# Shared down products by halves, ring slots refilled at use, and reciprocal roots as one GpSimd power

### What does this kernel compute?

```python
def attn(x):                      # x = layernorm(x)
    a = tanh(x @ WA.T); b = x @ WB.T
    g = sigmoid(x @ Wg.T + bg); dx = x @ WD.T + bD
    h_t = a_t * h_(t-1) + b_t     # along the 512 tokens
    return (h @ WC.T) * g + dx * (1.0 - g)

def ffn(x):                       # x = layernorm(x)
    shared = silu(x @ shared_gate_w) * (x @ shared_up_w) @ shared_down_w
    probs = softmax(x @ router_w); p2, i2 = top_k(probs, 2)
    routed = sum(p * (silu(x @ gate_w[i]) * (x @ up_w[i])) @ down_w[i] for p, i in (p2, i2))
    return routed + shared

x = x + attn(layernorm(x)); x = x + ffn(layernorm(x))
```

### What does the change do?

- Norms: of the twelve VectorE steps one is left in place (`var_eps`, variance plus epsilon); the root is one GpSimd `pow` with -0.5 behind its sends; the twelfth step (`shift`) now stands on VectorE behind the next turn's scan and gated activation. The first two sequences keep the Newton steps.
- The shared down product of two token blocks is one group, feature half by feature half: the first half waits for the first half's low part alone.
- Ring slots are loaded again once the results of the slot's pair are computed and its targets read (`taken`), not once its scatters have landed. Between the passes all eight second rows are loaded in this way, then come one wait for all scatters of the first pass and the loads of the sums.
- Around the last turns some VectorE and GpSimd steps are put in another order, and the runs of empty matmuls (`keep_running`) get longer (3 to 7, 8 to 12).

```diff
...
@@ -374,6 +377,11 @@
                 for h in range(2):
                     sp.dma_start(ring[:, 2 * r + h, 0:D], sums[bass.ds(at[h], P), :]).then_inc(sums_in[r], W)
 
+            def taken(q):
+
+                wait_apart(sp, by_ready, q + 1)
+                wait_apart(sp, target_ready, q + 1)
+
             at = starts_of(0)
             for m in range(SLOTS):
                 wait_apart(sp, sent0[m], W * J * B // SLOTS)
@@ -390,25 +398,39 @@
                 for g in range(2):
                     at = starts_of(16 * i + 8 * g)
                     for m in range(4):
-                        wait_apart(sp, by_sent[4 * g + m], 2 * W * i)
+                        taken(8 * i + 4 * g + m - RING)
                         load_best(8 * i + 4 * g + m, 4 * g + m, at[2 * m:2 * m + 2])
-
             n = HALF // 16
             at = starts_of(P) + starts_of(P + 8)
             for m in range(RING):
+                taken(8 * n + m - RING)
+                load_second(8 * n + m, m, at[2 * m:2 * m + 2])
+
+            for m in range(RING):
                 wait_apart(sp, by_sent[m], 2 * W * n)
-                if m < RING - 1:
-                    load_second(8 * n + m, m, at[2 * m:2 * m + 2])
-            load_sums(8 * n, 0, at[0:2])
-            load_sums(8 * n + 1, 1, at[2:4])
-            load_second(8 * n + RING - 1, RING - 1, at[2 * RING - 2:2 * RING])
-            for m in range(2, RING):
+            for m in range(6):
                 load_sums(8 * n + m, m, at[2 * m:2 * m + 2])
-            with sp.Fori(n + 1, 2 * n) as i:
+            late = at[12:16]
+            at = starts_of(P + 16)
+            for m in range(4):
+                taken(8 * n + m)
+                wait_apart(sp, y_summed, m + 1)
+                load_second(8 * n + RING + m, m, at[2 * m:2 * m + 2])
+                if m < 2:
+                    load_sums(8 * n + 6 + m, 6 + m, late[2 * m:2 * m + 2])
+                else:
+                    for k in (2 * m - 4, 2 * m - 3):
+                        load_sums(8 * n + RING + k, k, at[2 * k:2 * k + 2])
+            at = starts_of(P + 24)
+            for m in range(4):
+                taken(8 * n + 4 + m)
+                load_second(8 * n + RING + 4 + m, 4 + m, at[2 * m:2 * m + 2])
+                load_sums(8 * n + RING + 4 + m, 4 + m, at[2 * m:2 * m + 2])
+            with sp.Fori(n + 2, 2 * n) as i:
                 for g in range(2):
                     at = starts_of(16 * i + 8 * g - 16 * n + P)
                     for m in range(4):
-                        wait_apart(sp, by_sent[4 * g + m], 2 * W * i)
+                        taken(8 * i + 4 * g + m - RING)
                         load_second(8 * i + 4 * g + m, 4 * g + m, at[2 * m:2 * m + 2])
                         load_sums(8 * i + 4 * g + m, 4 * g + m, at[2 * m:2 * m + 2])
             for r in range(RING):
@@ -427,12 +449,19 @@
                     last = pe.matmul(dst, lhs(a, c), rhs(b, c), start=m == 0, stop=m == len(steps) - 1)
                 return last
 
-            def shared_down_of(k, j):
-                if j == 0:
-                    pe.wait_ge(innerT_ready, 2 * k + 2)
-                at = (j % 2) * D
-                three_passes(shared_out[j // 2][:, at:at + D], lambda a, c: innerT[a][:, c, j * P:(j + 1) * P],
-                             lambda b, c: wshd[b][:, c, :]).then_inc(dn_done, 1)
+            def shared_down_of(k, g):
+
+                for c in range(KC):
+                    if g == 0:
+                        pe.wait_ge(innerT_ready, 2 * k + c + 1)
+                    for h in range(2):
+                        j = 2 * g + h
+                        for a, b in PASSES:
+                            end = pe.matmul(shared_out[g][:, h * D:(h + 1) * D], innerT[a][:, c, j * P:(j + 1) * P],
+                                            wshd[b][:, c, :], start=h == a == b == c == 0,
+                                            stop=h == 1 and c == KC - 1 and a == 1)
+                        if c == KC - 1:
+                            end.then_inc(dn_done, 1)
 
             def last_shared_down(k):
 
@@ -594,18 +623,16 @@
                     recurrent(0)
                 if tail and front:
                     shared_down_of(k - 1, 0)
-                    shared_down_of(k - 1, 1)
                 if last_back:
                     pe.wait_ge(gated_ready, 2 * B)
-                    keep_running(zv[1], 3)
+                    keep_running(zv[1], 7)
                 if back:
                     back_transposes(0)
                     back_transposes(1)
                 if last_back:
                     keep_running(zv[1], 7)
                 if tail and front:
-                    shared_down_of(k - 1, 2)
-                    shared_down_of(k - 1, 3)
+                    shared_down_of(k - 1, 1)
                 if last:
                     last_shared_down(k - 1)
                 if front:
...
@@ -650,15 +679,13 @@
                         end = pe.matmul(misc[:, 0:TOP * E], ones[:], chosen_sum[:, j].rearrange("q k e -> q (k e)"),
                                         start=j == 0, stop=j == J - 1)
                     end.then_inc(count_done, 1)
-                if back:
-                    shared_up(1)
 
             pe.wait_ge(const_ready, 1)
             front_transposes(0, 0)
             front_transposes(0, 1)
             half_steps(half)
 
-            keep_running(tr[1], 8)
+            keep_running(tr[1], 12)
             pe.wait_ge(tab_step, 18)
             for c in range(4):
                 last = pe.matmul(misc[0:1, c * P:(c + 1) * P], table_cols[:, c:c + 1], ident[:],
@@ -1235,11 +1262,15 @@
 
                 if last_back:
 
-                    all_places(k - 1, mt)
                     odds_reciprocal(k - 1)
+                    places(k - 1)
                     odds_of(k - 1)
+                    count(k - 1)
                     odds_total(k - 1)
+                    places_from_base(k - 1)
                     best_weight(k - 1, mt)
+                    places_chosen(k - 1)
+                    slots(k - 1, mt)
                     h2T_rest(0)
                     h2T_rest(1)
                     gated_inner(k - 1, 1)
@@ -1251,13 +1282,13 @@
                     below_best()
                     below_second()
                     choose()
-                    expert_lo(1)
+                    odds_reciprocal(k)
                     add_shared(0)
-                    odds_reciprocal(k)
                     odds_of(k)
                     odds_total(k)
                     best_weight(k, m)
                     add_shared(1)
+                    expert_lo(1)
                     gated_inner(k, 0)
                     all_places(k, m)
                     inner_lo(k, 0)
@@ -1281,6 +1312,12 @@
                                            ALU.mult, ALU.add).then_inc(scanned, 1)
                 if tail:
                     gated_inner(k - 1, 1)
+                if back and front:
+
+                    dve.wait_ge(xn_ready, J * (s + 2))
+                    dve.wait_ge(rstd_ready, s + 1)
+                    dve.scalar_tensor_tensor(shift[:], moments[:, p, :, 0], -1.0, rstd[:], ALU.mult,
+                                             ALU.mult).then_inc(newton, NEWTON)
                 if front:
                     dve.wait_ge(states_hi, 2 * f + 1)
                     dve.tensor_tensor(state_parts[32:32 + N, :], states[:], state_parts[0:N, :].bitcast(F32),
@@ -1364,16 +1401,12 @@
                 if back:
                     choose()
                     dve.wait_ge(h2_ready, J * k + J)
-                dve.wait_ge(xn_ready, J * (s + 3))
                 if stats_next:
                     dve.wait_ge(ln1_moments, J * (s + 3) + J)
                 dve.wait_ge(ln2_moments, J * f + J)
-                for i in range(6):
-                    next_newton(i)
+                dve.tensor_scalar(var_eps[:], moments[:, 1 - p, :, 1], EPS, None, ALU.add).then_inc(spread_ready, 1)
                 if back:
                     gated_inner(k, 0)
-                for i in range(6, NEWTON):
-                    next_newton(i)
 
                 if s in DOWN_SPLIT:
                     down_lo(DOWN_SPLIT.index(s))
...
@@ -1643,11 +1677,13 @@
                         wait_apart(pool, filled, 4 * W)
                     send_second(0)
                     send_second(1)
-                    if not last:
+                    if s < B - 2:
                         send_second(2)
                 if front:
                     x_plus_c(1)
                 if tail and not last:
+                    if s >= B - 2:
+                        send_second(2)
                     send_second(3)
                 if last_back:
                     odds_from_tanh()
@@ -1655,15 +1691,25 @@
                     wait_apart(pool, shared_added, 2 * k - 1)
                     send_best(0)
                     send_best(1)
+                    if s == B - 2:
+                        odds_from_tanh()
```

(20 more changed lines are left out.)

### What did one profiled run look like?

How to read it: one execution, slowest core, us unless ns; L and a number is a source line. 1 busy time by engine, 2 the same in 40 slices (tenths; PEclk the granted TensorE clock), 3 DMA queues, 4 the chain that set the end, 5 groups by cost and what they waited for, 6 DMA issues and landing times.

```text
span 656.9 us, 16214 instructions
## 1 busy us (share of the span) xinstructions
PE 592.8 (90%) x4306; PEld 534.2 (81%) x4307; DVE 536.4 (82%) x1614; ACT 334.2 (51%) x668; POOL 374.7 (57%) x498
## 2 busy tenths in 40 slices
PE   1689999999999999999998989899999967999992
PEld 1678888888888888888886849899999967998991
DVE  8769999999999999999988787677777855787872
ACT  5456457655755576556655405344444423444440
POOL 3311664456445744575457644577777645767775
PEclk9989999999999999999999999899999988999997
DMA  7932532454143312620222265777888485888870
GB/s 240 360 87 81 178 117 87 153 178 141 65 158 124 127 53 90 249 98 33 77 87 99 105 229 190 228 228 247 253 263 256 114 247 160 266 247 269 273 218 11
DMA packets 77967, 109.82 MB, mean 167 GB/s; under 512 B 11511, under 2 KB 54829, under 8 KB 77910
## 3 DMA queue, kind: packets, MB, share of 16 engines
q1 hardware_dynamic: 62038, 66.91, 34.3%
q0 software_dynamic: 15872, 42.24, 17.0%
HBM read 58.43 MB, written 54.85 MB: 172 GB/s over the span
## 4 chain that ended last, share of the span: by engine, by line
DVE 31%; issue 25%; POOL 12%; DMA 10%; PE 9%; ACT 7%; SPq 3%; POOLq 1%; DVEq 0%; ACTq 0%
PE zv L427 4%; POOL second_rows L1599 3%; DMA ring<-best_rows 3%; POOL out L1685 3%; DMA sums<-y,target 3%; DVE states L1280 3%; DVE act_s L1108 3%; POOL sums L1685 2%; DVE raw L1099 2%; DVE ring L1092 2%; POOL x_c L1595 2%; PE tr L421 2%; DVE innerT L1189 2%; DMA ring<-second_rows 2%; ACT ring L761 2%
## 5 line engine op out<-in xcount | busy, mean ns | idle before, releaser
L427 PE MATMUL zv<-w_hi,bx 128*128 x640 | 142.1, 307 | 0.7 <-DVE bx L1462 0.7
L491 PE MATMUL zv<-wgd,xT 128*128 128x256 f32 x768 | 105.4, 293 | 0.8 <-DVE gate_t L1082 0.8
L1685 POOL DMA_INDIRECT sums<-y,target x80 | 78.7, 984 | 43.8 <-issue 21.9
L1685 POOL DMA_INDIRECT out<-y,target x80 | 79.1, 988 | 41.0 <-issue 19.4
L427 PEld LDWEIGHTS zv<-w_hi,bx 128*128 128x128 f32 x640 | 100.1, 195 | 0.9 <-issue 0.9
L491 PEld LDWEIGHTS zv<-wgd,xT 128*128 128x128 f32 x768 | 99.3, 194 | 1.9 <-DVE gate_t L1082 1.0
L1599 POOL DMA_INDIRECT second_rows<-ring x64 | 73.2, 1143 | 29.9 <-issue 17.6
L961 ACT ACTIVATE bx<-tr 128x512 fp32r<-128x512 f32 x79 | 47.3, 599 | 75.9 <-PE tr L421 75.0
L421 PE MATMUL tr<-ident,ring 128*128 128x128 f32 x448 | 68.2, 281 | 19.0 <-DMA ring<-second_rows 11.2
L1462 DVE TENSOR_TENSOR bx<-tr,bx 128x512 fp32r<-128x512 f32 x80 | 55.3, 691 | 28.3 <-ACT bx L961 27.8
L1605 POOL DMA_INDIRECT best_rows<-ring,slot x64 | 61.6, 963 | 21.0 <-issue 15.9
(11 more groups left out here) (226 smaller groups left out, 1430.9 us busy)
## 6 DMA issues: line engine op xcount, KB each, us to landing
ring<-best_rows SPq DMA_DIRECT2D x80, 258.0 KB
ring<-second_rows SPq DMA_DIRECT2D x80, 130.0 KB
ring<-sums SPq DMA_DIRECT2D x80, 128.0 KB
xs<-in_x SPq DMA_DIRECT2D x16, 512.0 KB, 3.9
best_rows<-fill_rows SPq DMA_DIRECT2D x2, 2064.0 KB, 16.2
second_rows<-fill_rows SPq DMA_DIRECT2D x2, 1040.0 KB, 11.9
raw_w<-in_gate_w SPq DMA_DIRECT2D x16, 128.0 KB
raw_w<-in_up_w SPq DMA_DIRECT2D x16, 128.0 KB
```

The lines of the kernel that those rows point to most:

```text
L427: last = pe.matmul(dst, lhs(a, c), rhs(b, c), start=m == 0, stop=m == len(steps) - 1)
L491: end = pe.matmul(two[:, h], xT[a][:, c, rows], wgd[b][:, c, at:at + D], start=at > 0 and h == 0 and (a, b, c) == (0, 0, 0), stop=at == 0 ...
L1685: pool.indirect_dma_start(out=rows, out_offset=bass.IndirectOffsetOnAxis(ap=target[:, r, h:h + 1], axis=0), in_=y[:, r, h, :], in_offset=N ...
```

### How long did it take before?

| | |
|---|---|
| median of 3 runs | 658.23 us (656.69 to 658.93) |
| profiled execution | 658.62 us, span 656.9 us |
| TensorE busy | 592.8 us, 90% |
| VectorE busy | 536.4 us, 82% |
| ScalarE busy | 334.2 us, 51% |
| GpSimd busy | 374.7 us, 57% |
| mean DMA rate | 167 GB/s |

### What was expected?

Part one was taken as bound by two cycles of nearly one length, TensorE's and VectorE's, part two by TensorE's waits for rows. 658 less 10 (part one) less 12 (part two) gave 636 us, likely within 626 to 649.

### Faster or slower?

Run time went down by 4.1%.

The changed kernel took 630.44 us (median of 9, 628.99 to 633.53) against 657.46 us before (median of 10): ratio 0.9593, 95% interval 0.9573 to 0.9613, that is 27 us less. The profiled execution of the changed kernel has a span of 629.1 us.

What follows compares the result with a forecast made beforehand.

Steps and rivals of the forecast that it cites:

- Part one: Turns ahead of the starts: states and `innerT` about 1 us sooner, 0.7 us a turn, 10 us over 14 or 15 turns.
- the Newton steps of VectorE delay the low part of `innerT`: Part one: Newton steps, 1.1 us between `var_eps` and `act_s`, set that part; TensorE waits 0.58 us a turn for it.
- the marked wait of 0.58 us: Part one: TensorE's one gap in each turn, for the low part of `innerT`; 8.0 us over 14 turns.
- TensorE alone bounds the turn: Part one: with states and `innerT` about 1 us sooner, only TensorE sets the turn, about 20.9 us against 21.6.
- The halves: Part one: down products start one low part earlier, a help within the 0.7 us a turn; no size of their own.
- Part two: TensorE's waits, 11.2 us for second rows and 6.2 for best rows, mostly removed by refilling slots before scatters land; 12 us off.
- the clock's part: Part two: gain from the clock, 0.81 and 0.83 between the passes, counted within the 12 us; no size of its own.
- above all between the passes: Part two: where early refill should remove most waiting; TensorE was busy 4.04 and 7.12 of 10 us there.
- a DMA share near 0.87 limits what more can come: Part two: the DMA share was taken as the limit on gain beyond the 12 us.
- The rival that the forecast named: Part one: GpSimd power late, `shift` holds VectorE ahead of the states; 3 us, 14 times, about 678 us; slower 0.06.
- The last turns and the longer empty matmuls: End of part one: the changes to the last turns and longer empty matmuls come to nothing.

### Why was the prediction right, and which of its terms was too small?

**The total.** Forecast were 636 us (626 to 649) and a faster kernel; measured were 630.44 us, 27 us less than before where 22 was forecast. The main cause is the refill of the ring: with the new loads of the ring alone the kernel fell from 656.8 to 641.0 us (ratio 0.978), and with the GpSimd power and the moved shift alone to 647.7 us (0.987). The two nearly add: 15.7 and 9.1 us make 24.8, of about 27; the down products by halves show 1 to 2 us of the rest in the early turns (below).

**Part one: 10 us forecast, 9.1 measured, by two errors that cancel, which is luck.** The 9.1 us come from one trace before and one after, up to the table of starts. Two more traces with the same part one as the changed kernel were 1.8 and 1.7 us shorter (the table is ready at 371.3 and 371.4 against 373.1 us), so the gain lies between 9 and 11 us. The forecast read that the Newton steps of VectorE delay the low part of `innerT`, so that TensorE has a gap in every turn. That holds: the opening product of a turn and the down product came from 8.03 us apart (204.57 and 212.60) to 7.03 (202.43 and 209.46). But the turn fell from 21.6 to 20.48 us, not to the forecast 20.9: the sum took little more than the marked wait of 0.58 us, while the states were also late (their product began 0.43 us after the one ahead of it, later 0.19), and TensorE got back the whole 1.1 us. On the other side the step "TensorE alone bounds the turn" failed in three turns. There the reciprocal of the odds stands ahead of the scan in VectorE's list and needs a GpSimd step that the change puts behind the power: VectorE waited 7.1 us for it in the three turns, which took 21.5 to 21.8 us, 0.3 to 0.5 us more than before where the middle turns took 1.1 less. With that step put ahead of the power in those turns they took 20.48 us, 3.4 us less for the three together. The forecast priced the work taken off VectorE and not what waits behind the work put on GpSimd.

**The halves.** The forecast named them as a help. Put alone into the kernel before they showed no gain (657.38 us, ratio 1.0006, interval 0.998 to 1.003): the wait for `innerT` went and a wait for the state parts came, since both hang on the same list of VectorE. With the power in place the low part is in time without them in the middle turns, but not in the early ones: with the halves undone in the changed kernel four early turns waited 2.1 us for it, one of them took 22.8 in place of 21.8 us, and the last turn opened 1.4 to 2.0 us later. The kernel took 634.15 us, 2.4 to 3.7 more than two timings with them. The rest of that difference lay in the second pass of its trace, at a granted clock of 0.83 from 515 to 525 us; kernels that have the halves showed the same, so it does not belong to them.

**Part two: 12 us forecast, 15.7 measured by the new ring loads alone and 18.7 between the trace before and the trace after; this is the term that was too small.** From the table of starts to the end, three traces with the old loads took 274.8, 272.7 and 271.6 us, six with the new ones 256.0 to 258.6: 15.7 us between the means, so the 18.7 of this pair of traces is the upper end. The forecast took 12 of the 17.4 us that TensorE waited for loads, the clock's part with it. In the pair the waits alone fell by 13.9 us, to 3.5. What such a wait drags with it came on top: TensorE's busy time from the starts to the last result fell from 242.95 us (131.97 in the first pass, 16.84 between the passes and 94.14 in the second) to 233.74 for the same matmuls, 9.2 us; 13.9 and 9.2 less the 4.8 us of the tail make 18.3, of 18.7. About half of those 9.2 us is the clock. Before, the granted clock was 0.92 from 400 to 420 us and 0.81 to 0.85 from 530 to 560 us; it was 1.00 in the stretches that answer to them. Those are means of the two levels, 1.2 and 2.4 GHz, in stretches in which TensorE had stood idle. The first matmuls after the longest wait, and the same group once the clock was back (kernel before):

```profile
539.07 1.11 PE L421 MATMUL tr<-ident,ring 128*128 128x128 f32 x4 [5.42 <-DMA ring<-second_rows]
539.84 0.78 PE L427 MATMUL zv<-w_hi,bx 128*128 x2
...
544.02 0.48 PE L427 MATMUL zv<-w_hi,bx 128*128 x2
```

TensorE was busy 10.7 us at the lower level in part two. The same run of matmuls took 3.13 us there (from 553.42) and 1.73 at the upper one (from 557.65), so an estimated 4.8 us of the 9.2 are the clock's; the other 4.4 were not traced to a cause. The Trainium skill, "TensorE: Matmul & The Clock Gate", section "What's actually happening", says that throttling is the default and activity releases it; by that rule the gaps cost twice, and the trace agrees: 0.81 where TensorE was busy 4.04 of 10 us, 1.00 where it was busy all the time. Not every gap does it: the changed kernel kept 1.00 from 510 to 520 us, busy 7.32 of 10, and another execution with the same part two showed 0.83 from 515 to 525.

By place the gain of the pair is 9.9 us in the first pass, 6.2 between the passes, and 7.4 in the second pass, less 4.8 in the tail. The forecast expected it "above all between the passes"; most of it lies in the loops. With the two loops waiting for landed scatters again, and only the order between the passes new, the first pass was 6.4 us longer and the whole kernel 8 to 11 us slower (639.48 us, ratio 0.976 against 0.959 and 0.962 in two timings of the change).

**Why a slot is free so much earlier.** Before, SyncE waited for a scatter that starts after the result is made, costs GpSimd about 1 us for each of its two halves, and then lands; landings of the first pass's scatters on the chain of waits took 4.16, 4.81, 4.33, 4.54 and 2.64 us. The results and the targets are all that is read from the slot, so the load need not wait for any of that. The Trainium skill, "DMA: Bandwidth & Descriptors", section "Anatomy of one DMA — SWDGE (gpsimd) path", puts most of a DMA's fixed cost of about 2.0 us on the receipt of the write, not on its setup; no run here shows that split. By its formula, 2.0 us plus the bytes by 436 GB/s, a scatter of 128 KB would be an estimated 2.3 us; the trace comes near that once (2.64 us) and shows nearly twice as much in the other four. What makes the difference was not tested.

**That a DMA share near 0.87 limits what more can come was wrong.** After the change the share was 0.91 at 400 to 420 us and 0.95 at 520 to 530 us, with 289 GB/s, and TensorE did not wait. From the last sums to the last result TensorE is busy 92.09 of 93.6 us, so the results come at its pace. The end of the kernel is now set by GpSimd, which sends for long stretches without a wait for anyone else (its timeline in the changed kernel, two of forty pairs):

```profile
564.19 1.00 POOL L1731 DMA_INDIRECT out<-y,target  x1 [0.16 <-POOL target L1721]
565.49 0.99 POOL L1731 DMA_INDIRECT out<-y,target  x1 [0.30 <-issue]
566.48 0.23 POOL L1721 TENSOR_TENSOR target<-ring,repeats 128x2 int32<-128x2 int32 x1
566.86 1.00 POOL L1731 DMA_INDIRECT out<-y,target  x1 [0.16 <-POOL target L1721]
568.17 0.99 POOL L1731 DMA_INDIRECT out<-y,target  x1 [0.30 <-issue]
```

A pair costs it 2.67 us here, and its first scatter of the pass waits for the first sums, 7.9 us behind the first result, as before:

```profile
510.84 1.00 POOL L1731 DMA_INDIRECT out<-y,target  x1 [6.54 <-DVE y L1526]
```

Before, results came so slowly that GpSimd caught up: its last scatter started 5.5 us behind the last result. Now results come in 109.7 us and its scatters take 112.1, so the last one starts 10.3 us behind the last result (622.9 against 612.6 us). That is the 4.8 us that the tail gave back. With the two loops put back the tail was 11.9 us again.

**The rival that the forecast named was near.** Slower had 0.06, by a power that comes late, at 678 us. The power takes 1.69 us and is ready 0.3 us before VectorE asks. Made twice, it held VectorE 1.38 us in the turn read; the middle turns were 21.6 us as before, the early ones up to 24.3, and the kernel took 650.27 us, about 19 us more than with one power. No row ahead of the change had its price.

**The last turns and the longer empty matmuls** were forecast to come to nothing. From the last turn's opening product to the starts it takes 47.7 us before and 47.8 after. With the norms alone, without the reordering, it was 46.6; but three other traces of kernels with the reordering show 46.6 to 46.7 as well, so the traces show neither a cost nor a gain. A wait of TensorE for `innerT` (1.3 us) and one for `chosen_sum` (0.8 us) in the last turns stand in the changed kernel's trace and not in that of the norms alone. It was not run by itself.

### What carries over to other kernels?

Free a buffer at its last read, not when the transfer of what was made from it has landed; what that is worth is the wait plus the slower work behind it, part of it by the clock; here 15.7 us where 12 were forecast. When work moves to a less busy engine, read that engine's list for what stands behind it, in every kind of turn: here 1.7 us on an engine 57% busy held up a small step behind it in three turns of fifteen, and had only 0.3 us of room in the middle ones. Asking for half of a product's data first did not help while one list of instructions made all of its inputs late; beside the power it helped a little, in the few early turns in which the low part was still late. A stretch of one trace can differ by 1 to 3 us from the same stretch of another execution: before a small difference is given to an edit, look at kernels in which that stretch is the same.

### What did the runs show of the hardware?

- A GpSimd power of 128x8 fp32 elements takes 1.69 us, where its product of 128x4 takes 0.21 us, and the ten small VectorE steps that it stands in for took about 0.2 us each.
- An indirect DMA that scatters 128 rows of results costs GpSimd 0.99 us and 0.30 us to the next one; two of them with a step for the targets took 2.67 us; from the first to the last of 80 it was 112.1 us.
- The waits of 2.3, 5.4 and 3.5 us for ring loads (kernel before, ending at 416.1, 539.1 and 552.9 us) had the lower clock (1.2 GHz, a granted clock of 0.50) around or just behind their ends; two matmuls took 0.78 us at the lower level and 0.48 at the upper one.
- Loads and scatters together ran at 289 GB/s with a DMA share of 0.95 while TensorE was busy 10.00 of 10 us at a clock of 1.00.
